# The first stage of a two-layer graph network, unrolled, with its masks a group behind its sums

### What is the reference?

```python
# x: 4096 x 128, adj: 4096 x 4096 (sparse, positive or zero, diagonal set), 3 heads
adj_norm = adj.at[idx, idx].add(-diag)
node_support = adj_norm @ h                           # the sums of the first stage
for W, a in heads:
    hW = h @ W
    hp = (adj_norm > 0).astype(f32) @ hW              # the masks of the first stage
    hm = (adj_norm < 0).astype(f32) @ hW
    e_plus  = leaky_relu(concat([hp, hm], 1) @ a, 0.2)
    e_minus = leaky_relu(concat([hm, hp], 1) @ a, 0.2)
    att = softmax(where(adj_norm > 0, e_plus, where(adj_norm < 0, e_minus, -9e15)), 1)
    support += att * adj_norm @ hW
...                                                   # GRU cells, layer norm, a second layer over adj
```

### What was edited?

The loops over chunks become straight code. `adj_t` has five buffers instead of four, `negative` three instead of two. The semaphores `parts_ready` and `group_done` are split into one for `low`, one for `negative`, one for the group's sums and one for its masks. TensorE does the masks of group n-1 behind the sums of group n. The scores of a chunk are taken by VectorE at the first group two chunks later instead of group 6 of the next chunk; their copy out of PSUM moves from group 5 to 7, the store of the sums from group 7 to 5, and the score product one group later. At the start x_cols and x_rows come in halves, the first piece of adj between them, the small constants are issued by ScalarE, and the split of x and u is done in pieces between the first two groups. A wait on x_rows in the last phase is moved, and semaphores of the second phase are shared with a branch of it that these inputs do not take.

```diff
-        adj_t = sbuf("p0_adj_t", [P, RING, GROUP, CHUNK])
+        adj_t = sbuf("p0_adj_t", [P, ADJ, GROUP, CHUNK])              # ADJ = 5, RING = 4
-        negative = sbuf("p0_negative", [P, 2, GROUP, CHUNK], BF16)
+        negative = sbuf("p0_negative", [P, NEGATIVES, GROUP, CHUNK], BF16)   # 3
...
# SyncE
+            def load_adj(n):
+                c, g = divmod(n, GROUPS)
+                if n >= ADJ:
+                    sync.wait_ge(low_ready, n - ADJ + 1)
+                    sync.wait_ge(signs_ready, n - ADJ + 1)
+                sync.dma_start(adj_t[:, n % ADJ], io["adj_c"][c, g]).then_inc(in_adj[n % ADJ], 16)
+            for i in range(2):
+                sync.dma_start(x_cols[:, i * N // 2:(i + 1) * N // 2], ...).then_inc(in_x[i], 16)
+            load_adj(0)
+            for i in range(2):
+                sync.dma_start(x_rows[:, PIECES[i]], ...).then_inc(in_x_rows[i], 16)
+            for n in range(1, LAST_TURN):
+                load_adj(n)
...
# ScalarE
+            def round_adj(n):
+                act.wait_ge(in_adj[n % ADJ], 16 * (n // ADJ + 1))
+                if n >= RING:
+                    act.wait_ge(group_summed, n - RING + 1)
+                nc.scalar.copy(high[:, n % RING], adj_t[:, n % ADJ]).then_inc(high_ready, 1)
+            def find_signs(n):
+                if n >= RING:
+                    act.wait_ge(group_masked, n - RING + 1)
+                nc.scalar.activation(signs[:, n % RING], adj_t[:, n % ADJ], ACT.Sign).then_inc(signs_ready, 1)
...
+            for n in range(2, LAST_TURN):
+                c, g = divmod(n, GROUPS)
+                round_adj(n)
+                find_signs(n)
+                if c >= 2 and g == 3:
+                    store_scores(c - 2, c % 2)
+                if c and g == 7:
+                    raw_scores(c - 1, (c - 1) % 2)
+                if c and g == 5:
+                    store_sums(c - 1, (c - 1) % 2, c == CHUNKS - 1)
...
# VectorE
+            def rest_of_adj(n):
+                dve.wait_ge(high_ready, n + 1)
+                if n >= 2:
+                    dve.wait_ge(group_summed, n - 1)
+                nc.vector.tensor_tensor(low[:, n % 2], adj_t[:, n % ADJ], high[:, n % RING].bitcast(F32),
+                                        ALU.subtract).then_inc(low_ready, 1)
+            def find_negative(n):
+                dve.wait_ge(signs_ready, n + 1)
+                if n >= NEGATIVES:
+                    dve.wait_ge(group_masked, n - NEGATIVES + 1)
+                nc.vector.tensor_scalar(negative[:, n % NEGATIVES], signs[:, n % RING], 0.0, None, ALU.is_lt) \
+                  .then_inc(negative_ready, 1)
...
+            for n in range(2, LAST_TURN):
+                c, g = divmod(n, GROUPS)
+                rest_of_adj(n)
+                find_negative(n)
+                if c:
+                    ...                                # g 1, 2, 3: diag_scores, mask_sums, neighbour_sums
+                if c >= 2 and g == 0:
+                    final_scores(c - 2, c % 2, (c - 2) // 2)
...
# TensorE
+            for n in range(1, LAST_TURN):
+                c, g = divmod(n, GROUPS)
+                if g == 0:
+                    sum_diag(c)
+                sum_group(n)                           # waits for low_ready
+                if n == TILES // GROUP // 2 + 1:
+                    pe.wait_ge(u_ready, 2)
+                sum_masks(n - 1)                       # waits for negative_ready
+                if c and g == 3:
+                    score_sum(c - 1, (c - 1) % 2)
+            sum_masks(LAST_TURN - 1)
```

More of the change, by code:

```diff
@@ L88, in score_phase @@
         RING = 4
+        ADJ = 5
+        NEGATIVES = 3
+        PIECES = (slice(0, TILES // 2), slice(TILES // 2, TILES))
+        LAST_TURN = GROUPS * CHUNKS
         x_rows = sbuf("p0_x_rows", [P, TILES, H])
@@ L124, in score_phase @@
         in_w = semaphore("p0_in_w")
-        in_x = semaphore("p0_in_x")
-        in_x_rows = semaphore("p0_in_x_rows")
-        in_adj = [semaphore(f"p0_in_adj{i}") for i in range(RING)]
+        in_x = [semaphore(f"p0_in_x{i}") for i in range(2)]
+        in_x_rows = [semaphore(f"p0_in_x_rows{i}") for i in range(2)]
+        in_adj = [semaphore(f"p0_in_adj{i}") for i in range(ADJ)]
         in_diag = [semaphore(f"p0_in_diag{i}") for i in range(2)]
@@ L139, in score_phase @@
         signs_ready = semaphore("p0_signs_ready")
-        parts_ready = semaphore("p0_parts_ready")
-        group_done = semaphore("p0_group_done")
+        low_ready = semaphore("p0_low_ready")
+        negative_ready = semaphore("p0_negative_ready")
+        group_summed = semaphore("p0_group_summed")
+        group_masked = semaphore("p0_group_masked")
         sums_ready = semaphore("p0_sums_ready")
@@ L161, in _ @@
         def _(sync):
[L162 to L182, removed]
+            def load_adj(n):
[5 more added lines that the diff above has]
+            for i in range(2):
+                sync.dma_start(x_cols[:, i * N // 2:(i + 1) * N // 2], io["x_cols"][:, i * N // 2:(i + 1) * N // 2]) \
+                    .then_inc(in_x[i], 16)
+            load_adj(0)
+            for i in range(2):
+                sync.dma_start(x_rows[:, PIECES[i]],
+                               io["x"].rearrange("(t p) h -> p t h", p=P)[:, PIECES[i]]).then_inc(in_x_rows[i], 16)
+            for n in range(1, LAST_TURN):
+                load_adj(n)
             sync.wait_ge(flag_ready, 1)
@@ L188, in load_diag @@
             def load_diag(c, half):
-                act.dma_start(diag[:, half], io["diag_row"][:, bass.ds(c * CHUNK, CHUNK)]
+                act.dma_start(diag[:, half], io["diag_row"][:, c * CHUNK:(c + 1) * CHUNK]
                               .broadcast_to([P, CHUNK])).then_inc(in_diag[half], 16)
@@ L196, in raw_scores, with store_sums @@
                 nc.scalar.copy(raw[:, half], ps_scores[0:SELECTED, :]).then_inc(raw_ready, 1)
-            def store(c, half, last):
+            def store_sums(c, half, last):
                 act.wait_ge(sums_ready, c + 1)
-                act.dma_start(dram["sums"][:, bass.ds(c * CHUNK, CHUNK)], sums[:, half]) \
+                act.dma_start(dram["sums"][:, c * CHUNK:(c + 1) * CHUNK], sums[:, half]) \
                    .then_inc(out_sums[half], 16)
-                act.wait_ge(scores_ready, c + 1)
-                act.dma_start(dram["scores"][:, bass.ds(c * CHUNK, CHUNK)], scores[:, half]) \
-                   .then_inc(out_scores[half], 16)
@@ L205, in store, with store_scores @@
                 if not last:
                     load_diag(c + 2, half)
[L208 to L218, removed]
+            def store_scores(c, half):
+                act.wait_ge(scores_ready, c + 1)
+                act.dma_start(dram["scores"][:, c * CHUNK:(c + 1) * CHUNK], scores[:, half]) \
+                   .then_inc(out_scores[half], 16)
@@ new lines, in round_x @@
+            def round_x(q):
+                part = slice(q * TILES // QUARTERS, (q + 1) * TILES // QUARTERS)
+                act.wait_ge(in_x_rows[q // 2], 16)
+                nc.scalar.copy(x_high[:, part], x_rows[:, part]).then_inc(x_high_ready, 1)
+            act.dma_start(w[:], io["w_t"]).then_inc(in_w, 16)
+            act.dma_start(a[:], io["a"]).then_inc(in_w, 16)
+            act.dma_start(select[:], io["select"]).then_inc(in_w, 16)
+            act.dma_start(select_diag[:], io["select_diag"]).then_inc(in_w, 16)
@@ L220, in _ @@
+            act.dma_start(limit[:], io["limit"]).then_inc(in_w, 16)
             load_diag(0, 0)
@@ L223, in _ @@
             nc.scalar.copy(wa[:], ps_setup[:, 0:SCORES]).then_inc(wa_ready, 1)
[L224 to L236, removed]
+            round_adj(0)
+            round_x(0)
+            round_x(1)
+            find_signs(0)
+            round_adj(1)
+            round_x(2)
+            round_x(3)
+            find_signs(1)
+            for n in range(2, LAST_TURN):
[8 more added lines that the diff above has]
+                    store_sums(c - 1, (c - 1) % 2, c == CHUNKS - 1)
+            store_scores(CHUNKS - 2, 0)
             raw_scores(CHUNKS - 1, 1)
-            store(CHUNKS - 1, 1, True)
+            store_sums(CHUNKS - 1, 1, True)
+            store_scores(CHUNKS - 1, 1)
             for half in range(2):
@@ L254, in _, with rest_of_x @@
                 nc.vector.tensor_copy(wa_placed[:, at:at + SCORES], wa[:]).then_inc(wa_ready, 1)
-            for q in range(QUARTERS):
+            def rest_of_x(q):
                 part = slice(q * TILES // QUARTERS, (q + 1) * TILES // QUARTERS)
@@ L260, in _, with split_u @@
                                         ALU.subtract).then_inc(x_low_ready, 1)
[L262 to L275, removed]
+            def split_u(i):
+                piece = PIECES[i]
+                before = (2 * SPLITS - 1) * i
+                dve.wait_ge(u_summed, i + 1)
+                nc.vector.tensor_copy(u[:, piece], ps_setup[:, piece.start * SCORES:piece.stop * SCORES]
```

(156 more changed lines are left out.)

### What did one profiled run look like?

The page is one execution under the profiler, slowest core; times in us unless marked ns, Lnnn a source line. Parts: engine busy times, 40 slices in busy tenths (PEclk is TensorE's granted clock), DMA queues, the critical chain, the costliest instruction groups (busy, mean ns, idle before and its releaser), DMA issues. The chain is left out here.

```text
span 1506.6 us, 19201 instructions
## 1 busy us (share of the span) xinstructions
PE 1351.4 (90%) x6272; PEld 934.8 (62%) x6272; DVE 1310.6 (87%) x1235; ACT 1105.3 (73%) x1058; POOL 512.7 (34%) x340
## 2 busy tenths in 40 slices
PE   6999999728999999999999999999997486599997
PEld 5655555414666666666666666666665365478886
DVE  4888888745999999999999999999996389978896
ACT  5988899447887887887878878878674365656774
POOL 0000000013555556556556556456554044020100
PEclk9999999958999999999999999999999799899999
DMA  8777777292555555555555555554231533489994
GB/s 299 266 274 269 278 263 273 98 354 75 176 174 167 175 168 158 185 168 163 177 164 173 173 158 186 169 163 132 91 91 51 186 105 128 169 311 353 358 370 168
DMA packets 71891, 295.93 MB, mean 196 GB/s; under 512 B 8812, under 2 KB 14444, under 8 KB 53916
## 3 DMA queue, kind: packets, MB, share of 16 engines
q1 hardware_dynamic: 68108, 288.41, 56.8%
q10 hardware_dynamic: 3696, 6.46, 1.2%
HBM read 288.38 MB, written 6.46 MB: 196 GB/s over the span
## 5 line engine op out<-in xcount | busy, mean ns | idle before, releaser
L693 POOL TENSOR_TENSOR p_weighted_low<-p_weighted,p_weighted_high 128x640 fp32r<-128x640 f32 x256 | 406.5, 1588 | 364.4 <-ACT p_weighted_high L799 364.4
L799 ACT CAST p_weighted_high<-p_weighted 128x1536 fp32r<-128x1536 f32 x256 | 378.4, 1478 | 157.1 <-DVE p_weighted L971 141.8
L971 DVE TENSOR_TENSOR p_weighted<-p_ps_look,p_adj_t 128x1536 f32<-128x1536 f32 x256 | 447.4, 1748 | 21.0 <-PE p_ps_look L1132 19.4
L979 DVE TENSOR_TENSOR p_weighted_low<-p_weighted,p_weighted_high 128x896 fp32r<-128x896 f32 x256 | 337.4, 1318 | 0.5 <-ACT p_weighted_high L799 0.5
L1143 PE MATMUL p_ps_gathered<-p_weighted_high,x_high 128*128 128x512 f32 x768 | 242.4, 417 | 0.0
L1143 PE MATMUL p_ps_gathered<-p_weighted_low,x_high 128*128 128x512 f32 x768 | 226.5, 396 | 0.9 <-POOL p_weighted_low L693 0.5
L1143 PE MATMUL p_ps_gathered<-p_weighted_high,x_low 128*128 128x512 f32 x768 | 227.2, 397 | 0.0
L322 DVE TENSOR_TENSOR p_low<-p_adj_t,p_high 128x2048 fp32r<-128x2048 f32 x64 | 146.4, 2287 | 34.8 <-PE p_ps_masks L405 32.2
L1143 PEld LDWEIGHTS p_ps_gathered<-p_weighted_high,x_high 128*128 128x128 f32 x768 | 134.2, 188 | 60.7 <-issue 29.3
L1143 PEld LDWEIGHTS p_ps_gathered<-p_weighted_low,x_high 128*128 128x128 f32 x768 | 144.6, 188 | 38.1 <-DVE p_weighted_low L979 1.5
L1143 PEld LDWEIGHTS p_ps_gathered<-p_weighted_high,x_low 128*128 128x128 f32 x768 | 144.8, 188 | 34.0
(11 more groups left out here) (147 smaller groups left out, 1816.9 us busy)
## 6 DMA issues: line engine op xcount, KB each, us to landing
p_adj_t<-in_adj_c SPq DMA_DIRECT2D x138, 1024.0 KB, 5.2
p_stage<-in_adj SPq DMA_DIRECT2D x128, 512.0 KB, 3.8
p_adj_t<-in_adj_c SPq DMA_DIRECT2D x108, 512.0 KB, 3.6
p_diag<-in_diag_row ACTq DMA_DIRECT2D x8, 256.0 KB, 4.1
p_x_cols<-in_x_cols SPq DMA_DIRECT2D x1, 2048.0 KB, 7.8
neighbour_sums<-p_sums ACTq DMA_DIRECT2D x8, 256.0 KB, 3.7
edge_support<-p_support_t ACTq DMA_DIRECT2D x8, 256.0 KB, 2.4
p_inputs<-neighbour_sums SPq DMA_DIRECT2D x8, 256.0 KB, 2.9
```

Of the source, the lines that this page charges most:

```text
L693: nc.gpsimd.tensor_tensor(columns(weighted_low, m)[:, 0:POOL_COLUMNS], columns(weighted, m)[:, 0:POOL_COLUMNS], columns(weighted_high, m)[ ...
L799: nc.scalar.copy(weighted_high[:, m % LEAD], weighted[:, m % WEIGHTED]).then_inc(high_ready, 1)
L971: nc.vector.tensor_tensor(weighted[:, m % WEIGHTED], ps_look[:], adj_t[:, i % ADJ, k].unsqueeze(1).broadcast_to([P, HEADS, CHUNK]), ALU.mu ...
L979: nc.vector.tensor_tensor(columns(weighted_low, m)[:, POOL_COLUMNS:], columns(weighted, m)[:, POOL_COLUMNS:], columns(weighted_high, m)[:, ...
```

### How long did it take before?

| | |
|---|---|
| time, median of 3 (lowest to highest) | 1510.32 us (1508.49 to 1510.69) |
| profiled execution: time, span | 1508.47 us, 1506.6 us |
| TensorE matmul (PE), VectorE (DVE), ScalarE (ACT) busy | 1351.4 (90%), 1310.6 (87%), 1105.3 (73%) us |
| DMA | 295.93 MB, mean 196 GB/s |
| `high` of a group, L213 ACT | 64 times, mean 1899 ns |
| `signs` of a group, L214 ACT | 64 times, mean 1908 ns |
| `low` of a group, L322 DVE | 64 times, mean 2287 ns |
| `negative` of a group, L325 DVE | 64 times, mean 684 ns |

### Did it help?

New time over old: 0.9948, so faster.

The changed kernel takes 1501.47 us (median of 5, 1497.31 to 1503.04) beside 1509.3 us for the kernel before on the same chip: ratio 0.9948, 95% interval 0.9933 to 0.9963. That is 7.8 us faster, inside the forecast range and 4.5 us slower than the point in it.

The account below looks back on a forecast made before the run. The prediction took TensorE, nearly always busy in the first stage, as the bound, leaving its waiting inside and before its start. 6 us at the front plus 7 inside made 13, giving 1497 us, between 1489 and 1504.

Parts of the forecast that it names:

- TensorE is the limit inside, and its waiting is what can be gained: First stage: TensorE, busy 36.68 to 38.34 of each 40 us, leaves only its own waiting to gain inside.
- This term, 7 in the sum: Inside the first stage: 6 to 8 of TensorE's 9.9 us waiting for negative masks saved, entered as 7 us.
- Putting masks a group behind the sums takes the masks out of the sums' way: First stage, inside: the new mask order was to help remove TensorE's 9.9 us of waits for VectorE's negative masks.
- Taking the scores later lets ScalarE run on: First stage, inside: ScalarE, standing 17.4 us for scores before storing and rounding the next group, could continue.
- The front brings 6 us: Start of first stage: the second group's sums begin near 30 us instead of 36.36, 6 us earlier.
- the second adj piece is the sixth MB, landing near 25.5 us; rounding 1.9 and the low part 2.3 give a start near 30 us: Front of first stage: transfers at about 3.6 us per MB set when the second group's sums start, 6 us earlier.
- Unrolled code could stall for 33 us: First stage, seven later chunks: a 4.7 us ScalarE issue stall each, outweighing the 13, about 1530 us; slower had chance 0.04.

### Why was the prediction right on the time, and wrong in both terms?

The main cause of the 7.8 us is that TensorE's and VectorE's signals were split: one semaphore for both parts of VectorE, and one for TensorE's whole group, became two each. Before, TensorE could begin a group's sums only when VectorE had made both the low part (2.29 us) and the negative mask (0.69 us), and VectorE could begin the next low part only when TensorE had done the sums and the masks of the group two before. With separate waits the sums need the low part alone, and the low part needs sums alone. Joining the waits again, with the masks behind their own sums, took a chunk (512 of the 4096 rows) from 31.46 to 32.62 us, the end of the stage from 291.1 to 302.5 us and the whole kernel from 1501.80 to 1515.89 us, and brought back 10.6 us of waiting of TensorE for the negative masks; splitting them without the lag of the masks and without the later scores left the chunk at 31.82, where the kernel before took 32.98. So of the 10.7 us gained over seven chunks about 8.1 are the split's and 2.5 the later scores'. Which of the two halves of the split matters more was not tried, nor whether it needs the added buffers.

Point by point:

- *TensorE is the limit inside, and its waiting is what can be gained: right.* It went from 36.7 to 38.3 us busy in 40 to 39.85, and the chunk from 32.98 to 31.45 us. The forecast held back: it counted 6 to 8 of the 9.9 us of waiting for masks, as VectorE's two low buffers might keep some. VectorE does still wait 19.3 us for TensorE's sums, but inside the stage TensorE waits for nothing; seven chunks gave 10.7 us. This term, 7 in the sum, was mis-sized by 3 to 4 us.
- *"Putting masks a group behind the sums takes the masks out of the sums' way": wrong as a cause.* With the masks put back behind their own sums, the chunk stayed at 31.46 us and the kernel took 1501.80 us. TensorE does the same mask products in either order; between the sums of one group and those of the next but one there are two lots of masks in both orders, so VectorE has the same room for its low part. The split semaphores that came with the lag did the work.
- *Taking the scores later lets ScalarE run on: right in direction, small.* Taking them early again cost 0.35 us a chunk, 2.5 us in all, although the wait of ScalarE that it removed measured 17.4 us. So most of that wait was not on the path.
- *The front brings 6 us: wrong, and in sign.* It lost about 3.5. The step that failed is "the second adj piece is the sixth MB, landing near 25.5 us; rounding 1.9 and the low part 2.3 give a start near 30 us". The piece came even sooner (its rounding began at 23.24 us), and its low part was ready at 30.6. But the second group's sums began at 35.59, since each engine works its program in order: VectorE had the first split of u ahead of its first low part, TensorE was at the first group's sums until 31.95 us and then had 3.8 us of u's second half between the first two groups. And u itself, the set-up products of x_cols, began late, as the constants, now issued by ScalarE while SyncE sent off 3 MB of x_cols and adj, landed by 12.66 us instead of 5.84. That was the main loss: with the constants issued first by SyncE again the kernel took 1497.29 us and the stage was over 3.9 us sooner; with the whole old front, 1497.88 us and 5.5 us sooner, of which an estimated 2 us are TensorE's clock. Nor does an early second group carry through: with the constants first its sums began at 31.69 us, near the forecast, but the third group's only about 0.5 us ahead of the kernel before.
- *Unrolled code could stall for 33 us: it did not.* ScalarE's waits for which the profile shows no cause but issue came to 4.3 us, the longest 0.8, against one of 4.7 before.

So 13 us were forecast as 6 and 7; 7.8 came out as about 3.5 lost at the front and 11 gained inside. The two misses partly cancelled, and that the time still fell into the range is in part luck. The front should have been followed engine by engine, in program order, not by its transfers alone.

On the constants: they were issued in the first 3.7 us both times, by SyncE ahead of its large transfers before, by ScalarE beside them after. The Trainium skill ("DMA: Bandwidth & Descriptors", section "Issuing engines are not separate DMA queues") says that transfers issued by different engines run on the same 16 DMA engines and interleave. The trace agrees: a queue of their own did not get the small constants past the large pieces; they landed 6.8 us later than in the kernel before, where they went first.

### What carries over to other kernels?

Where one semaphore says "both parts are ready" or "the whole group is done", ask which consumer needs which part; splitting it can free an engine pair that is bound by two buffers, and needs no new order of work. When a start-up is reordered, write down each engine's instructions in order up to the first steady group: small loads that everything hangs on go first (3.9 us here), and set-up work put "between" groups stays in that engine's order and can hand back what the earlier start won. And when several things change at once, undo them one by one before naming the cause: here the one that gave the change its name was worth nothing.

### What did the runs show of the hardware?

TensorE's clock fell in the middle of its work. Windows of the changed kernel around the second half of u (columns as above, the granted clock third from the end):

```profile
34.00:35.00 1.00, 1.00 (x11) 1.00 (x10) 0.00 (x0) 1.00 (x2) 0.00 (x0) 1.00 0.80 328
36.00:37.00 1.00, 1.00 (x4) 0.71 (x4) 0.86 (x5) 1.00 (x2) 0.00 (x0) 0.50 0.00 0
```

Right behind the 32 six-column products of u (31.95 to 35.7 us) the granted clock is 0.50, 1.2 instead of 2.4 GHz, though TensorE was busy all along; the second group's products then came every 0.43 us until about 39 us, where they come every 0.23 at the full clock. That u's products caused the fall is not shown. With the constants first the same fall shows behind the same products, 0.50 from 31 to 37 us. Nor did the slow second group set the pace: the third group's sums waited 1.88 us more for their low part, which VectorE reached almost without a gap from the end of u's second half on.

At the very start the granted clock was not to be trusted: the kernel before shows 1.00 from 30 to 35 us, where its products took 0.63 us each, as those of the changed kernel do from 36 to 38 us, where 0.50 is granted, and not the 0.39 to 0.40 of later.

```profile
34.00:35.00 1.00, 1.00 (x4) 0.69 (x3) 0.00 (x0) 1.00 (x2) 0.00 (x0) 1.00 0.93 303
```

The Trainium skill ("TensorE: Matmul & The Clock Gate", section "Seeing it yourself") warns that the recorded events of the clock can be unreliable; the trace agrees, and the durations of equal products are the better witness.
